# Idle operands multiplied on TensorE around the context transposes and in the first attention unit

## The edit

A block of the unused tile `pT` is cleared, and TensorE multiplies it by itself into the bank `SC[1]`: six times before the first transposes, once after each of the first seven tiles, six times after the last. In the first attention unit it multiplies a piece of `xnT_hi` by 512 columns of the same: 10 times before `times_v(0, 0, 0)`, into the bank `WO[0]`, and 12 times after it, into `QK[0]`. No product is read. The three new waits are for the clearing and for VectorE's last reads of the two banks.

```diff
+        rows_cleared = sem("rows_cleared")
...
+            def busy_rows(n):
+
+                for _ in range(n):
+                    pe.matmul(SC[1][:, 0:P], pT[:, 0, 0:P], pT[:, 0, 0:P], start=True, stop=True)
+
+            def busy_columns(n, dst):
+
+                for _ in range(n):
+                    pe.matmul(dst[:, :], xnT_hi[:, 0, 0:P], xnT_hi[:, 0, 0:UTOK], start=True, stop=True)
+
+            pe.wait_ge(rows_cleared, 1)
+            busy_rows(6)
             pe.wait_ge(d_ident, 16)
...
             for n in range(TILES):
                 transpose_ctx(n)
+                busy_rows(1 if n < TILES - 1 else 6)
             pe.wait_ge(tr_dve, TILES)
...
             for h in range(1, GROUP):
                 second_q(h)
+            pe.wait_ge(qk_dve, QK_Q + 3)
+            busy_columns(10, WO[0])
             times_v(0, 0, 0)
+            pe.wait_ge(qk_dve, QK_Q + GROUP + 1)
+            busy_columns(12, QK[0])
             with pe.Fori(0, KV_HEADS - 1) as g:
                 unit(g, 2 * g + 1, 1, g, new_wq=CH * (g + 1))
...
+            dve.memset(pT[:, 0, 0:P], 0.0).then_inc(rows_cleared, 1)
             dve.memset(minus_half[:, :], -0.5).then_inc(const_set, 1)
```

## The computation

```python
x = x + _L0_attn_ref(_layernorm(x), mask, weight, bias)      # block-masked linear layer
x = x + _L0_xattn_ref(_layernorm(x), ctx, ctx, pos, mask2, Wq, Wk, Wv, Wo)
x = x + _L0_ffn_ref(_layernorm(x), A, B, Wr)                 # top 2 of 4 LoRA experts

# _L0_xattn_ref: 32 query heads, 8 key/value heads, head size 128
q, k, v = query @ Wq, key @ Wk, value @ Wv
q, k = rope(q), rope(k)
attn = softmax(where(mask == 0, -1e9, q @ k.T / sqrt(128)))
return (attn @ v) @ Wo
```

## Where the time went without the edit

| what | value |
|---|---|
| median of 3 runs | 597.12 us (595.93 to 597.38) |
| the profiled execution: its time, its span | 597.13 us, 595.2 us |
| PE busy | 568.0 us, 95% of the span |
| DVE, ACT, POOL busy | 432.8, 260.2, 254.2 us |
| PE in the chain that ended last | 84% |
| mean granted TensorE clock | 0.987 |

### Profiler output for the unedited kernel

How to read it: one execution, slowest core, us unless ns; L and a number is a source line. 1 busy time by engine, 2 the same in 40 slices (tenths; PEclk the granted TensorE clock), 3 DMA queues, 4 the chain that set the end, 5 groups by cost and what they waited for, 6 DMA issues and landing times.

```text
span 595.2 us, 9035 instructions
## 1 busy us (share of the span) xinstructions
PE 568.0 (95%) x2978; PEld 463.2 (78%) x2978; DVE 432.8 (73%) x765; ACT 260.2 (44%) x545; POOL 254.2 (43%) x206
## 2 busy tenths in 40 slices
PE   5989999999969999999999999999999999999993
PEld 5977889897756787878778787877878787787782
DVE  5687775827788577776867877677777768777954
ACT  4352343443566254534625444372644446262412
POOL 0163424215448328607633851753385175344113
PEclk9999999999988999999999999999999999999998
DMA  8850303061303030230202013021101302100003
GB/s 302 276 157 18 125 11 131 0 160 37 127 15 106 2 107 35 70 106 0 106 7 98 35 70 106 0 106 32 73 35 70 106 0 106 35 0 0 1 2 141
DMA packets 28810, 43.38 MB, mean 73 GB/s; under 512 B 5684, under 2 KB 14132, under 8 KB 28792
## 3 DMA queue, kind: packets, MB, share of 16 engines
q1 hardware_dynamic: 28792, 43.15, 21.7%
HBM read 33.18 MB, written 6.29 MB: 66 GB/s over the span
## 4 chain that ended last, share of the span: by engine, by line
PE 84%; DVE 7%; POOL 4%; issue 3%; ACT 1%; DMA 0%; POOLq 0%; ACTq 0%; SPq 0%; DVEq 0%
PE bank L446 24%; PE bank L447 23%; PE bank L448 23%; PE bank L633 5%; PE bank L648 4%; PE bank L452 2%; PE bank L714 1%; POOL wide_lo L1488 1%; DVE raw L1049 1%; POOL rope_tmp L1548 1%; POOL xacc L1590 1%; DVE mid_lo L1014 1%; PE bank L482 1%; POOL k_rot L1518 1%; DVE xacc L1014 1%
## 5 line engine op out<-in xcount | busy, mean ns | idle before, releaser
L769 ACT ACTIVATE rope_tmp<-bank 64x512 f32<-64x512 f32 x160 | 94.7, 592 | 124.4 <-PE bank L448 93.1
L1548 POOL TENSOR_TENSOR rope_tmp<-rope_tmp,sinT 128x512 f32<-128x512 f32 x64 | 82.3, 1297 | 112.1 <-ACT rope_tmp L769 112.1
L446 PE MATMUL bank<-wide_hi,mid_hi 128*128 128x512 f32 x320 | 125.1, 391 | 2.0 <-DVE rope_tmp L1014 1.7
L447 PE MATMUL bank<-wide_lo,mid_hi 128*128 128x512 f32 x320 | 124.5, 389 | 0.0
L448 PE MATMUL bank<-wide_hi,mid_lo 128*128 128x512 f32 x320 | 124.5, 389 | 0.0
L446 PE MATMUL bank<-xnT_hi,wide_hi 128*128 128x512 f32 x256 | 101.7, 397 | 0.3 <-POOL wide_lo L1488 0.3
L1488 POOL TENSOR_TENSOR wide_lo<-raw,wide_hi 128x512 fp32r<-128x512 f32 x64 | 88.2, 1410 | 29.8 <-ACT wide_hi L769 29.8
L448 PE MATMUL bank<-xnT_hi,wide_lo 128*128 128x512 f32 x256 | 99.8, 390 | 0.0
L447 PE MATMUL bank<-xnT_lo,wide_hi 128*128 128x512 f32 x256 | 99.8, 390 | 0.0
L1014 DVE TENSOR_TENSOR rope_tmp<-bank,cosT 128x512 f32<-128x512 f32 x80 | 55.1, 688 | 49.9 <-ACT rope_tmp L769 49.1
L769 ACT ACTIVATE mid_hi<-bank 128x512 fp32r<-128x512 f32 x65 | 33.6, 602 | 105.5 <-PE bank L648 105.5
(11 more groups left out here) (128 smaller groups left out, 831.0 us busy)
## 6 DMA issues: line engine op xcount, KB each, us to landing
raw<-in_L_xattn_Wq SPq DMA_DIRECT2D x8, 1024.0 KB, 7.2
raw<-in_L_xattn_Wo SPq DMA_DIRECT2D x8, 1024.0 KB, 5.2
v_scratch<-turned SPq DMA_DIRECT2D x16, 256.0 KB, 2.2
v_now<-v_scratch SPq DMA_DIRECT2D x8, 512.0 KB, 3.3
k_rot<-k_rot SPq DMA_DIRECT2D x7, 512.0 KB, 3.0
raw<-in_ctx SPq DMA_DIRECT2D x8, 256.0 KB, 4.1
q_mem<-in_L_xattn_Wv SPq DMA_DIRECT2D x4, 512.0 KB, 4.9
q_mem<-in_L_xattn_Wk SPq DMA_DIRECT2D x4, 512.0 KB, 5.9
```

Of the source, the lines that this page charges most:

```text
L446: pe.matmul(dst, lhs[0], rhs[0], start=first, stop=False)
L447: pe.matmul(dst, lhs[0], rhs[1], start=False, stop=False)
L769: return act.activation(dst, src, ACT.Copy)
L1548: pool.tensor_tensor(swapped[:, b, :], swapped[:, b, :], sinT[:, t * UTOK:(t + 1) * UTOK], ALU.mult).then_inc(rope_sin, 1)
```

## Measured

About level: a run takes 0.25% less time than it did.

The changed kernel takes 594.99 us (median of 22 runs, 593.52 to 597.63), the kernel before in the same comparison 597.12 us (22 runs, 595.08 to 598.68). The ratio on record is 0.9975, 95% interval 0.9963 to 0.9986, which is also the ratio of the two means (595.16 and 596.68 us); the two medians alone would give 0.9964. So the kernel is faster, by about 0.25%, and whether by more than 0.3% the interval leaves open. The profiled execution took 596.14 us and spans 593.3 us.

The account below looks back on a forecast made before the run. The prediction took TensorE, busy 95% of the span, to set the pace. From 597.1 us it subtracted 1.2 us for the start and 1.0 us for the scores, giving 594.9 us, range 593.6 to 596.9.

Parts of the forecast that it names:

- Only the clock can be won: Whole kernel: TensorE is busy 95% of the span and the change adds work only where it waits, so only clock is gained.
- The start saves 1.6 us: First projections: 17 matmuls that took 3.56 us would take about 1.9 us at full clock; 1.2 us counted as passing on.
- a later wait for VectorE keeping the rest: After the first projections: a later 1.7 us wait of TensorE for VectorE may keep some of the 1.6 us saved.
- The product with V saves nothing: First attention unit: the scores wait until 180.00 for rotated queries from VectorE, whose chain doesn't contain this product.
- The twelve leave 2.4 us of waiting: Before the next scores: the twelve fillers end near 177.6, leaving 2.4 us, slightly more than the 2.2 us that lost the clock.
- 1.0 us was counted for 1.7: Next scores: 1.7 us gained if the clock is still up, given a little over half, so 1.0 us.
- its two terms, 1.2 and 1.0 us: Gains subtracted from 597.1 us: 1.2 us at the start, 1.0 us at the scores in attention.
- Its chance of 0.57 for a gain of over 0.3%: Whole kernel: faster by over 0.3% was given 0.57, within 0.3% 0.38, slower 0.05.

## Afterwards

### Why the prediction was right, and what it had not seen

The main cause: TensorE runs at full clock where it had fallen to 1.2 GHz after a wait, at two places from which everything behind it hangs, the first projections (in all five profiles of kernels with fillers there) and the scores of the second attention unit (in about half of the runs). Where the clock is lost at the first projections, the profiles show 25.21 us from there to the product behind a later wait for VectorE, and 23.7 us where it is held: 1.50 us. With the clock always held at the scores, by 21 fillers after the product with V in place of 12, taking the fillers away from the start lengthened the mean span, from a run's first to its last instruction, from 592.41 to 593.85 us, so the start is worth 1.44 us there. At the scores the changed kernel keeps the clock in twelve of 22 runs, as their spans and mean clocks tell, and those are 1.75 us shorter than the ten others: 12/22 x 1.75 = 0.95 us.

The two make 2.39 us, and the mean spans differ by 2.37 us (595.08 to 592.71). That they agree so closely is partly luck, for the shares depend on the order: the fillers at the start alone brought the mean span only 0.84 us down, to 594.24, and those of the attention unit the other 1.53 us. In the profile with the fillers at the start alone, the scores came 1.34 us earlier but then ran, with the projections behind them, at half clock for 6.1 us in place of 3.3 us, which took 1.18 us of it back. And the mean times of the comparison itself differ by 1.52 us, not by 2.4 us, with part of the rest outside the span of the instructions.

Point by point:

- Only the clock can be won, since TensorE is busy 95% of the span and the fillers sit in waits. Right. The profile after has six us more busy time on TensorE (573.9 against 568.0 us) and is 1.9 us shorter. Where a stretch of 3.56 us had held 17 matmuls at a clock of 0.53, it held 32 at 1.00. An execution without fillers at the start that kept the clock all the same was as quick there as one with them (23.69 and 23.71 us).
- The start saves 1.6 us, of which 1.2 us pass on, a later wait for VectorE keeping the rest. The size was nearly right, 1.50 us, and the deduction wrong: that later wait is 1.7 us before and after, and VectorE itself follows TensorE there. What takes something off the gain is the run: not every execution of the kernel without fillers at the start loses the clock there. With those fillers left out and those of attention kept, the profiled execution waited 2.00 us and yet ran 30 matmuls in 3.56 us at 1.00.
- The product with V saves nothing. Right: in the profile after it takes 2.00 us where it had taken 3.53 us, and the scores still come when VectorE has rotated the queries. With the ten fillers before it left out, the mean span was 592.30 us, no longer than with them.
- The twelve leave 2.4 us of waiting, after which the clock may or may not be up; 1.0 us was counted for 1.7. Right in kind and in size: 2.2 us were left, and the clock held in a little over half of the runs, 0.95 us in the mean. What the prediction did not see is that this is a matter of the run, and that the loss can come within the scores and not only in the wait. With 21 fillers, which left 0.21 us of that wait, the scores took 1.95 us in the profile and no run was long for want of clock.
- The forecast of 594.9 us meets the median of 594.99 us more closely than its two terms, 1.2 and 1.0 us for 1.44 and 0.95 us, would have it; that is partly luck. Its chance of 0.57 for a gain of over 0.3% is neither borne out nor refuted: the ratio is 0.9975 with an interval of 0.9963 to 0.9986, and 0.997 lies inside it.

The Trainium skill, on the page "TensorE: Matmul & The Clock Gate", section "Part 1: The HAM clock gate (the "warmup" mystery)", states that the gate behind this clock was traced at half and at full rate only, and that what watches TensorE runs freely and does not start anew with a kernel, so that the number of matmuls that the same kernel first runs at half clock differs from run to run. The windows of this case fit the two levels: 1.00, 0.50, and values between (0.60) only where a window spans a change. The two groups of spans, 1.75 us apart with nothing between, fit a difference from run to run, here in mid-kernel; that the free-running watch is its cause no run here shows.

### What to carry to other kernels

A matmul at half clock in the profile was worth looking into only where TensorE was what the rest waited for: the same remedy gave 1.44 us at the first projections and nothing at the product with V. A wait filled in part (12 fillers, 2.2 us left) kept the clock in about half of the runs, and filled to the end (21, 0.2 us left) in all as far as the spans tell, so the filler should reach close to the end of the wait. What one that reaches past it costs was not run. And one profile is one draw: where spans fall in groups with different mean clocks, read the clock of every run before pricing a loss that a single trace shows.

### What was not expected of the hardware

- Waits of the same or nearly the same length ended differently: after 2.00 us the first projections ran at 1.00, after 2.16 us at 0.52 to 0.53 in two other executions. After 2.90 us the product with V took 3.53 us in the kernel before and 2.00 us, at full clock, in a kernel with only the six fillers after the last transpose. Of the kernel with the fillers there left out and 21 in the attention unit, eleven of 12 spans lie at 593.4 us or above and one at 592.0.
- The clock need not fall during the wait. In the profile after, the scores that followed a wait of 2.2 us began at full clock and fell to half while TensorE was at work: a granted clock of 1.00 in their first 0.52 us, 0.60 in the next 0.50, and 0.50 from there to 182.2 us. In the profile with the fillers at the start alone it did fall in the wait before the scores, and stood at 0.50 when they began.
- In one profile the fillers made up for a clock lost before them. A product with V at half clock ended 1.1 us later, put the twelve fillers behind it later, and left 0.62 us of the next wait in place of 2.21, after which the scores ran at full clock.
